# Attention with a top-k mixture of experts on one core: VectorE's branch, router tables and masks in another order

### What does this kernel compute?

```python
xn = _layernorm(x, axis=-1)                                   # x: 1 x 2048 x 128, float32
# attention
qkv = einsum('btc,dc->btd', xn, W_attn) + b_attn              # 16 heads of 8
att = softmax(where(causal, q k^T / sqrt(8), -inf))
y = einsum('btc,dc->btd', att v, W_proj) + b_proj
# experts
probs = softmax(einsum('bsd,ed->bse', xn, choice_w))          # 8 experts
G, I = top_k(swapaxes(probs, -1, -2), 512)                    # tokens of each expert
h = silu(einsum('bekd,edf->bekf', take(xn, I), w1))           # f = 256
x_mlp = einsum('bekf,efd->bekd', h, w2)
out = x + y + zeros.at[b_idx, I].add(G[..., None] * x_mlp)
```

### What was edited?

VectorE's read of the flag moves ahead of the logits and its branch directly behind the last remainder; the softmax's second half moves behind the branch. A step is crowded when it ends a chunk or when the next step has two places to mask: steps 0, 2, 7, 9, 18, 20, 33 and 35 of each group. Search rounds, ranking and packing now take the next step that isn't crowded, two rounds in a row at most: the search's steps are 1, 3, 4, 6, 8, 10, 11, 13, ..., 25 instead of 0, 2, 4, ..., 30, and packing's are 30, 31, 32, 34, 37, 39, ..., 51 instead of 35 to 50. The token lists stay at step 53, the first expert goes from 56 to 58, and experts follow each other by 9.5 steps instead of 10. In each step VectorE takes the next step's mask ahead of the router's work. The group's values have two buffers, and the next group's are copied at step 31 of 36. GpSimd issues an expert's gathers ahead of its two weight loads.

```diff
-    SEARCH_APART = 2
-    SEL_AT = SEARCH_APART * ROUNDS + 1
-    RANK_AT = SEL_AT + 2
-    SLOT_AT = RANK_AT + 1
-    PACK_AT = SLOT_AT + 1
+    CROWDED = [k for k in range(NS) if k in CHUNK_END or len(STEPS[k + 1][2]) == 2]
+
+    def next_free(at, apart=1):
+        at += apart
+        while at % NS in CROWDED:
+            at += 1
+        return at
+
+    SEARCH_AT = [1]
+    while len(SEARCH_AT) <= ROUNDS:
+        close = len(SEARCH_AT) >= 2 and SEARCH_AT[-1] == SEARCH_AT[-2] + 1
+        SEARCH_AT.append(next_free(SEARCH_AT[-1], 2 if close else 1))
+    SEL_AT = next_free(SEARCH_AT[-1])
+    RANK_AT = next_free(SEL_AT, 2)
+    SLOT_AT = next_free(RANK_AT)
+    PACK_AT = [next_free(SLOT_AT)]
+    while len(PACK_AT) < NT:
+        PACK_AT.append(next_free(PACK_AT[-1]))
     PACK_LAG = 2
-    LIST_AT = PACK_AT + NT + PACK_LAG
+    LIST_AT = next_free(PACK_AT[-1], PACK_LAG)
...
-    EXPERT_AT, EXPERT_APART = LIST_AT + 3, 10
+    EXPERT_AT = LIST_AT + 5
...
-            _at = clear_of_half(max(_at + (3 if _turn == ("y", 0) else 1), EXPERT_AT + EXPERT_APART * _e + _d))
+            _at = clear_of_half(max(_at + (3 if _turn == ("y", 0) else 1), EXPERT_AT + 19 * _e // 2 + _d))
...
+    VALUES_STEP = NS - 5
...
-        v_grp = sb("v_grp", [P, NT, HG, 32])
+        v_grp = sb("v_grp", [P, 2, NT, HG, 32])
...
-            pool.memset(v_grp[:, :, :, :], 1.0).then_inc(s_const, 1)
+            pool.memset(v_grp[:, 0, :, :, D:], 1.0).then_inc(s_const, 1)
...
+            pool.memset(v_grp[:, 1, :, :, D:], 1.0).then_inc(s_vones, 1)
             pool.memset(spread, 1.0).then_inc(s_route, 1)
...
             def fetch(e):
-                pool.dma_start(w1_x[:, i, :], w1[e]).then_inc(s_got[i], 16)
-                pool.dma_start(w2_x[:, i, :, :], w2[e].rearrange("(f p) c -> p f c", p=P)).then_inc(s_got[i], 16)
                 for t in range(SLOT_TILES):
                     pool.indirect_dma_start(x_got[:, i, t, :], None, xn_dram, ...
+                pool.dma_start(w1_x[:, i, :], w1[e]).then_inc(s_got[i], 16)
+                pool.dma_start(w2_x[:, i, :, :], w2[e].rearrange("(f p) c -> p f c", p=P)).then_inc(s_got[i], 16)
...
             remainder(0, 1, 1)
+            dve.wait_ge(s_flag, 1)
+            loose = dve.value_load(flag[0:1, 0:1], min_val=0, max_val=1)
             dve.wait_ge(s_logit, 1)
...
             remainder(1, 1, 1)
-            dve.wait_ge(s_lexp, 1)
-            link(dve.reduce_sum(g_red[:, :], r_p[:, :, :], AX.X))
-            link(dve.reciprocal(g_red[:, :], g_red[:, :]))
-            dve.tensor_tensor(r_p[:, :, :], r_p[:, :, :], g_red[:, :].unsqueeze(2).broadcast_to([P, NT, E]),
-                              ALU.mult).then_inc(s_rp, 1)
-            dve.wait_ge(s_v, NC)
-            dve.wait_ge(s_const, N_CONST)
-
-            dve.wait_ge(s_flag, 1)
-            loose = dve.value_load(flag[0:1, 0:1], min_val=0, max_val=1)
             with dve.If(loose > 0):
...
+            dve.wait_ge(s_v, NC)
+            dve.wait_ge(s_const, N_CONST)
...
+            def group_values(g):
+                if g == 1:
+                    dve.wait_ge(s_vones, 1)
+                src = v_all[:, :, HG * D * g:HG * D * (g + 1)].rearrange("p n (h d) -> p n h d", h=HG)
+                dve.tensor_copy(v_grp[:, g % 2, :, :, 0:D], src).then_inc(s_vgrp, 1)
+
             def group(g):
-                src = v_all[:, :, HG * D * g:HG * D * (g + 1)].rearrange("p n (h d) -> p n h d", h=HG)
-                dve.tensor_copy(v_grp[:, :, :, 0:D], src).then_inc(s_vgrp, 1)
                 mask(g, 0)
                 for k in range(NS):
...
+                    if k + 1 < NS:
+                        mask(g, k + 1)
                     search(NS * g + k)
                     route(NS * g + k)
-                    if k + 1 < NS:
-                        mask(g, k + 1)
                     expert(NS * g + k)
+                    if k == VALUES_STEP and g + 1 < G:
+                        group_values(g + 1)
...
+            group_values(0)
+            dve.wait_ge(s_lexp, 1)
+            link(dve.reduce_sum(g_red[:, :], r_p[:, :, :], AX.X))
+            link(dve.reciprocal(g_red[:, :], g_red[:, :]))
+            dve.tensor_tensor(r_p[:, :, :], r_p[:, :, :], g_red[:, :].unsqueeze(2).broadcast_to([P, NT, E]),
+                              ALU.mult).then_inc(s_rp, 1)
             for g in range(G):
                 group(g)
```

More of the change, by code:

```diff
@@ L301, in block_kernel @@
         s_vgrp = sem("group_values_ready")
+        s_vones = sem("second_values_buffer_ready")
         s_accfree = sem("chunk_sum_copied")
@@ L914, in search @@
             def search(at):
-                if at % SEARCH_APART == 0 and at <= SEARCH_APART * ROUNDS:
-                    search_round(at // SEARCH_APART)
+                if at in SEARCH_AT:
+                    search_round(SEARCH_AT.index(at))
                 if at == SEL_AT:
@@ L985, in route @@
                     slot_step(last)
-                n = k - PACK_AT
-                if n in range(NT):
+                if k in PACK_AT:
+                    n = PACK_AT.index(k)
                     if n >= OB:
@@ L1208, in values @@
                     for h in range(HG):
-                        last = pe.matmul(acc[32 * h:32 * h + 32, first:first + width], v_grp[:, j, h, :],
+                        last = pe.matmul(acc[32 * h:32 * h + 32, first:first + width], v_grp[:, g % 2, j, h, :],
                                          probs[:, (NS * g + k) % PB, h, at:at + width],
@@ L1214, in search @@
             def search(at):
-                k = at // SEARCH_APART
-                if at % SEARCH_APART == 0 and k in range(1, ROUNDS + 1):
+                if at in SEARCH_AT[1:]:
+                    k = SEARCH_AT.index(at)
                     pe.wait_ge(s_above, k)
@@ L1231, in route @@
                       .then_inc(s_rank, 1)
-                n = k - PACK_AT - PACK_LAG
-                if n in range(NT):
+                if k - PACK_LAG in PACK_AT:
+                    n = PACK_AT.index(k - PACK_LAG)
                     pe.wait_ge(s_onehot, n + 1)
```

### Where does the old version spend its time?

The page is one execution under the profiler, slowest core; times in us unless marked ns, Lnnn a source line. Parts: engine busy times, 40 slices in busy tenths (PEclk is TensorE's granted clock), DMA queues, the critical chain, the costliest instruction groups (busy, mean ns, idle before and its releaser), DMA issues.

```text
span 360.4 us, 6205 instructions
## 1 busy us (share of the span) xinstructions
PE 308.3 (86%) x2430; PEld 105.7 (29%) x2430; DVE 189.7 (53%) x406; ACT 288.9 (80%) x328; POOL 120.5 (33%) x121
## 2 busy tenths in 40 slices
PE   1785739789799769896999999999999999999983
PEld 0452701122122213221223232323223232423162
DVE  5939945975764779954123725143127344251354
ACT  1197856789899749899599889999998999899920
POOL 8410200720000000008776718384754206150600
PEclk9999557999999859999899999999999999999997
DMA  6026268586101110103333605143333303050319
GB/s 175 0 87 205 61 235 336 176 178 75 54 22 45 46 54 31 53 2 120 111 97 45 167 30 87 55 55 103 47 92 86 82 17 70 6 83 10 31 36 259
DMA packets 35745, 31.78 MB, mean 88 GB/s; under 512 B 3704, under 2 KB 30544, under 8 KB 35712
## 3 DMA queue, kind: packets, MB, share of 16 engines
q1 hardware_dynamic: 27248, 24.00, 20.9%
q0 software_dynamic: 8464, 7.35, 12.8%
HBM read 14.36 MB, written 16.97 MB: 87 GB/s over the span
## 4 chain that ended last, share of the span: by engine, by line
PE 48%; DVE 20%; ACT 15%; issue 9%; DMA 3%; POOL 1%; SPq 1%; ACTq 0%; DVEq 0%
PE bank L1209 23%; ACT probs L725 13%; PE bank L1191 11%; PE bank L1265 5%; DVE probs L1044 4%; PE bank L1258 3%; DVE onehot L1000 3%; PE bank L1153 2%; DVE y_acc L1061 1%; DMA xn<-total_dram 1%; DVE xn L758 1%; PE bank L1251 1%; PE bank L1117 1%; POOL parts L611 1%; DVE cand L938 1%
## 5 line engine op out<-in xcount | busy, mean ns | idle before, releaser
L725 ACT ACTIVATE probs<-bank 128x1024 f32<-128x1024 f32 x272 | 255.8, 1056 | 32.6 <-PE bank L1191 31.9
L1209 PE MATMUL bank<-probs,v_grp 128*32 128x512 f32 (+3 forms) x1280 | 151.3, 556 | 20.6 <-DVE probs L1044 19.7
L1191 PE MATMUL bank<-q_aug,k_aug 51*128 51x512 bf16 (+3 forms) x640 | 90.3, 361 | 2.6 <-ACT probs L725 1.8
L634 POOL DMA_INDIRECT total_dram<-m_space,token x32 | 51.3, 1604 | 74.6 <-DVE m_space L1030 67.3
L1044 DVE TENSOR_TENSOR probs<-probs,causal 128x512 f32<-128x512 f32 (+1 forms) x80 | 46.6, 602 | 35.8 <-ACT probs L725 35.8
L1191 PEld LDWEIGHTS bank<-q_aug,k_aug 51*128 51x128 bf16 x640 | 22.3, 95 | 118.2 <-ACT probs L725 89.6
L1209 PEld LDWEIGHTS bank<-probs,v_grp 128*32 128x32 f32 x1280 | 27.5, 110 | 72.1 <-issue 21.7
L608 POOL DMA_DIRECT2D w_x<-in_L_ffn_w_dram x8 | 7.3, 913 | 85.1 <-DVE gate L1011 85.1
L611 POOL DMA_INDIRECT parts<-xn_dram,token x32 | 32.2, 1006 | 9.7 <-issue 9.7
L1020 DVE COPY m_space<-bank 128x512 f32<-128x512 f32 x16 | 11.0, 689 | 25.9 <-PE bank L1258 25.9
L1061 DVE COPY y_acc<-bank 128x512 f32<-128x512 f32 x16 | 11.1, 692 | 22.4 <-PE bank L1209 22.4
(11 more groups left out here) (132 smaller groups left out, 226.2 us busy)
## 6 DMA issues: line engine op xcount, KB each, us to landing
y_dram<-y_acc SPq DMA_DIRECT2D x16, 256.0 KB, 2.3
q_aug<-product_dram SPq DMA_DIRECT2D x32, 96.0 KB
k_aug<-product_dram SPq DMA_DIRECT2D x32, 96.0 KB, 2.2
w_x<-in_L_ffn_w_dram POOLq DMA_DIRECT2D x16, 128.0 KB
product_dram<-parts SPq DMA_DIRECT2D x4, 384.0 KB, 3.1
product_dram<-parts SPq DMA_DIRECT2D x6, 256.0 KB, 3.0
product_dram<-parts SPq DMA_DIRECT2D x2, 768.0 KB, 4.7
x_sb<-in_L_attn_x_dram SPq DMA_DIRECT2D x4, 256.0 KB, 3.4
```

What stands on the lines that cost most here:

```text
L634: pool.indirect_dma_start(total_dram, bass.IndirectOffsetOnAxis(ap=token[:, e, t:t + 1], axis=0), y_exp[:, e % 2, t, :], None, compute_op= ...
L725: act.activation(dst, src, ACT.Exp, scale=SCALE).then_inc(s_exp, 1)
L1191: last = pe.matmul(scores[(NU * g + u) % SB][:, a, at:at + width], k_aug[HEAD_ROWS[a], p, j * P:(j + 1) * P], q_aug[HEAD_ROWS[a], p, c * N ...
L1209: last = pe.matmul(acc[32 * h:32 * h + 32, first:first + width], v_grp[:, j, h, :], probs[:, (NS * g + k) % PB, h, at:at + width], start=( ...
```

### How long did it take before?

| | |
|---|---|
| median of 3 runs | 363.25 us (360.40 to 363.88) |
| the profiled execution's own time | 362.24 us |
| its span in the profile | 360.4 us |
| TensorE busy (PE) | 308.3 us, 86% |
| ScalarE busy (ACT) | 288.9 us, 80% |
| VectorE busy (DVE) | 189.7 us, 53% |
| GpSimd busy (POOL) | 120.5 us, 33% |
| exponentials, L725 | 272 of 1056 ns: 255.8 us |
| chain of waits, by engine | PE 48%, DVE 20%, ACT 15%, issue 9%, DMA 3% |

### Faster or slower?

Change in run time: -2.5%.

| | before | after |
|---|---|---|
| median | 360.48 us (10 runs, 359.42 to 365.94) | 352.07 us (10 runs, 350.44 to 352.80) |
| ratio after to before | | 0.9751, 95% interval 0.9719 to 0.9782 |
| profiled execution: its time, its span | 362.24, 360.4 us | 351.16, 349.1 us |
| TensorE's mean granted clock | 0.942 | 0.962 |

The kernel is faster by 2.5%, 9.0 us of 360.5. From the page of the kernel after: the span, the busy time of each engine, the chain of waits by engine, and the costliest group (busy, mean ns, idle before).

The account below looks back on a forecast made before the run. Through the attention groups ScalarE's exponentials and TensorE's products were taken to share the limit. The terms summed as 363.25 - 2.3 - 5 - 2.5 - 2.4 = 351 us, with a range of 346.5 to 357 us.

Parts of the forecast that it names:

- Change of group: From 115 to 140 us, masks first, no tables in crowded steps and values copied earlier should return 5 us.
- Branch: At the start, the branch runs under the last remainder; first mask near 50.7 instead of 53.0 us, 2.3 us gained.
- Remaining mask waits in the search and the later groups: TensorE's other waits for VectorE's masks: 2.5 us gained, since some turn into waits for staged queries.
- the steps of the search that now follow directly on each other cost little while TensorE has slack: In the search: consecutive search steps were claimed to cost little while TensorE has slack; no size given.
- Gathers ahead of the weights and a later first expert: At the first expert, the 3.2 us wait for gathered tokens should go almost wholly: 2.4 us gained.
- The prediction's rival: At consecutive search and expert steps, TensorE waits about 0.4 us at 40 steps: some 367 us; slower by over 1%, 0.04.

### Why was the prediction right in its level and wrong in two of its terms?

The main cause of the gain is the first change of group. (VectorE copies a sum out of the accumulator at the end of each chunk of 512 queries, 16 in all; the stretches below are timed between the starts of two such copies in the traces.) There VectorE used to make packing's multiplication (0.82 us), a one-hot table (1.22 us) and the value copy (0.42 us) between the copy of the last sum and the first masks, while TensorE sat idle and then ran at half clock; the stretch from the last sum of group 0 to the first of group 1 took 10.20 us and now takes 5.06. With two one-hot tables alone put back around that place, and the multiplication that goes with the first, the stretch took 9.98 us again and the kernel 356.96 us, where the changed one takes 352.07; each measured against the kernel before run beside it, that is 3.9 us.

- Change of group. The prediction put 5 us on VectorE's queue of value copy, token tables and masks between 115 and 140 us. The mechanism was right, the size low: the stretch itself gave 5.14 us, the steps ahead of it another 2.14. Not all of the 5.14 us is waiting: 2.2 lie ahead of the first product, 2.3 are products slowed by a granted clock of 0.5 behind it, and 0.6 are packing matmuls that moved out of the stretch.
- Branch, forecast 2.3 us: right. The prediction let VectorE go on 3.6 us after the start of the last remainder, with the branch running under that instruction; in the trace it was 3.67 us. From the router's row maximum, just ahead of the groups, to the second sum the trace gives 2.55 us, with a noise of over 1 us. With softmax, read and branch alone put back the idle time rose from 1.92 to 4.24 us and the kernel took 355.67 us, about 2.6 us more by the ratios. The traces also show what VectorE probably waits for. In the kernel before one packet of 0.01 MB moves on an instruction queue at 50.2 us, inside the idle time, and VectorE goes on at 52.68 us; in the changed kernel it moves at 45.4 us, under the last remainder, and VectorE goes on at 47.75 us; with the branch put back it is 49.1 and 51.38 us. The distance is 2.3 to 2.5 us each time; the profile doesn't say for which engine the packet was. The Trainium skill, "Runtime: NRT & Kernel Launch", section "Instruction fetch mechanics", says that a taken branch whose target is outside the fetched window waits for a fetch by DMA. The traces agree with that by these times, but for the name of the engine.
- Remaining mask waits in the search and the later groups, forecast 2.5 us: too high. From the first sum to the third the trace gives 0.6 us (36.09 us against 35.47), from the fifth to the seventh another 0.6, in the last groups nothing. Even the first 0.6 us are not the masks': with the branch alone put back that part took 37.40 us. The step that failed is "the steps of the search that now follow directly on each other cost little while TensorE has slack": TensorE's waits for the search rose from 0.5 to 3.6 us. With the old steps of the router and masks first, that part took 34.88 us. Masks first were needed to pay for the dense search: with the masks alone put behind the router's work the kernel took 356.76 us, 3.3 us more by the ratios.
- Gathers ahead of the weights and a later first expert, forecast 2.4 us: wrong, it was nothing. The wait for the first expert's operands was 3.2 us and stayed 3.3. Two steps of the argument failed. All six transfers of an expert count on one semaphore, so issuing the gathers first only makes a weight the last to land. And the first expert did not start two steps later against its list. The rule that keeps experts off half-width steps had already moved it from step 56 to 57 in the kernel before, so it moved by one step only, to 58. The list, though its own step is still 53, was made later too: its last packing matmuls moved from step 52 to 53, and it now stands behind the masks of step 54, 1.3 us after those matmuls, where before it followed them at once. With the masks alone put last the wait was 2.6 us; with the old steps of the router alone put back it stayed 3.3. From the list's last operation to the first transpose 9.8 us became 8.9, and TensorE came correspondingly earlier (6.6 us behind the list before, 5.7 after). The closer pace of the experts did next to nothing, as from the third expert on all but two of their steps are those of before.
- Open at this place: both kernels issue the first weight loads behind the list, which these don't need. Issuing them ahead of it was not tried, nor the order of gathers and weights by itself. A weight load of 128 KB took 2.7 us from its issue to landing (the profile's median). The Trainium skill, "DMA: Bandwidth & Descriptors", section "Anatomy of one DMA — SWDGE (gpsimd) path", gives a fixed 2.0 us and then the bytes at 436 GB/s, an estimate by that page of 2.3 us for such a load. The trace lies 0.4 us above that.
- The value of that wait was itself set too low. Started two more steps later, the experts found their operands, and the kernel took 345.32 us, 7.7 us less by the ratios. The trace has 5.66 us of that in the stretch with the first expert: 3.26 are the wait and 1.6 matmuls at half clock; the second expert's transpose and first product also moved out of that stretch.
- The prediction's rival, a search round or an expert's copy behind its mask making TensorE wait at 40 steps, did happen in the search, but 8 times and for 0.7 us at the longest.

The sum said 12.2 us; the trace shows 10.05 and the times 9.0 (0.0249 of 360.48 us). That the level of 351 us came so near (352.07) is in part luck: the terms for the mask waits and the gathers, 4.9 us together, gave 1.2 at the most, the change of group gave 2.3 more than its term, and the kernel before, 363.25 us in its first three runs, has a median of 360.48 us in ten, 2.8 us below the start of the sum.

### What carries over to other kernels?

Look for the place where an engine that isn't full stands between the last result of one stage and the first of the next: a multiplication of 0.8 us and a table of 1.2 us there, with one more table behind the first masks, cost 4.9 us of the trace more than the same work a few steps away. When loads that count on one semaphore are put in another order, the wait here only changed its name; what removed it was two more steps between the list and its use. Work moved ahead of other work in one engine's order delays that other work: the masks put first delayed the list. Price a wait of TensorE with the products behind it, not by its length alone.

### What did the runs show of the hardware?

- TensorE's granted clock fell from 1.00 to 0.5 (2.4 to 1.2 GHz) after idle times of 2.61 and 3.87 us at the change of group and of 3.26 us ahead of the first expert, and eight matmuls of 512 columns then took 1.75 to 1.94 us instead of 1.06. In the kernel before it was down from about 124 us on, ahead of the idle time of 2.81 us, after waits of 1.36 and 1.03 us with little work between them. After a single idle time of 2.39 us earlier in that kernel the eight matmuls took 1.06 us: one wait's length alone did not decide.
- VectorE's read of the flag and the passing over of the branch's body cost 4.46 us between two instructions; with the read ahead and the branch issued behind a 1.75 us instruction, 1.92 us stayed visible (1.44 to 2.29 us in the other kernels with the early branch).
